# Reordering the prologue, the Mamba slots and the lagging router of a four-layer kernel

## The edit

Prologue: the first quarter of the tokens is loaded ahead of the parameters; their statistics come before the weight copies; VectorE normalises all of them, where ScalarE did the first four tiles; the transposes `pe_A` and their copies are spread over the prologue, and none is left in the first slot. The wait of TensorE for the parameters moves to the end of the prologue.

Slots: VectorE's third tap of the second convolution group goes behind `yg`. The router's choice (R2) goes to the end of VectorE's second slot, and rank and scatter (R3) to the first slot of the next step, a lag of one more slot; what is left is done after the last slot. The rank uses the bank of `ygT` instead of that of `out`. The router writes `prob`, `onehot` and `pos` in place, without copies.

```diff
@@ router
-        R = router_stage(... rows_free=rows_free,
+        R = router_stage(... rows_free=rows_free, direct=True, rank_bank=b[6],
-            pe_wait_rank=lambda pe, s: pe.wait_ge(x_done, after(min(2 * s + 3, NT))))
+            pe_wait_rank=lambda pe, s: pe.wait_ge(ygT_done, after(min(2 * s + 4, NT))))
...
-        v.tensor_copy(r["prob"][:, bass.ds(2 * s, 2)], top[:, :]).then_inc(noted, 1)
-        v.tensor_copy(r["onehot"][:, bass.ds(2 * s, 2), :], hot[:, :, :]).then_inc(noted, 1)
+        if not direct:
+            v.tensor_copy(r["prob"][:, bass.ds(2 * s, 2)], top[:, :]).then_inc(noted, 1)
+            v.tensor_copy(r["onehot"][:, bass.ds(2 * s, 2), :], hot[:, :, :]).then_inc(noted, 1)
@@ pe_ygT, pe_out
+            if t == 0 and s > 1:
+                pe.wait_ge(R["ranks_read"], R["rank_read"](s - 2))
...
-            else:
-                pe.wait_ge(R["ranks_read"], R["rank_read"](s - 1))
@@ pe_before
             pe_xbc(pe, 0, 1)
+            pe_A(pe, 2)
             pe_xbc(pe, 0, 2)
+            pe_A(pe, 3)
             pe_cums(pe, 0)
+            pe_A(pe, 4)
             pe_csT(pe, 0)
-            pe_A(pe, 2)
+            pe_A(pe, 5)
             pe_xt(pe, 0, 0)
             pe_cb(pe, 0, 0)
-            pe_A(pe, 3)
+            pe_A(pe, 6)
+            pe_xbc(pe, 1, 0)
+            pe_A(pe, 7)
             pe_z(pe, 0, 0)
-            pe_xbc(pe, 1, 0)
-            pe_A(pe, 4)
             pe_xbc(pe, 1, 1)
-            pe_A(pe, 5)
+            pe_dt(pe, 1)
+            pe.wait_ge(par_done, 2 + KI)
@@ pe_slot
-            if (s, t) == (0, 0):
-                pe_A(pe, 6)
             if more:
                 pe_xt(pe, *following)
                 pe_cb(pe, *following)
+            if t == 0 and s > 1:
+                R3(pe, s - 2)
...
-            if t and s:
-                R3(pe, s - 1)
@@ act_setup, act_before
-            act.wait_ge(par_loaded, 16 * 7)
-            act.activation(neg_a[:, :], neg_a[:, :], ACT.Exp).then_inc(par_done, 1)
             for i in (0, 2, 4):
                 act.wait_ge(win_ps, i + 1)
                 act_copy_win(act, i)
+            act.wait_ge(par_loaded, 16 * 7)
+            act.activation(neg_a[:, :], neg_a[:, :], ACT.Exp).then_inc(par_done, 1)
...
-            act_xn(act, 0)
-            act_xn(act, 1)
@@ dve_before
-            dve_stats(v, 0, 4)
-            dve_shift(v)
+            dve_xn(v, 0)
+            dve_xn(v, 1)
             dve_stats(v, 4, 8)
             dve_stats(v, 8, 12)
+            dve_stats(v, 12, 16)
+            dve_par(v)
             dve_dt_head(v, 0)
+            dve_xn(v, 2)
             dve_conv(v, 0, 0)
             dve_dt(v, 0)
+            dve_xn(v, 3)
             dve_conv(v, 0, 1)
-            dve_stats(v, 12, 16)
+            dve_xn(v, 4)
             dve_conv(v, 0, 2)
-            dve_xn(v, 2)
-            dve_xn(v, 3)
-            dve_xn(v, 4)
+            dve_xn(v, 5)
+            dve_xn(v, 6)
+            dve_xn(v, 7)
+            dve_conv(v, 1, 0)
             dve_M(v, 0, 0)
-            dve_xn(v, 5)
-            dve_conv(v, 1, 0)
-            dve_xn(v, 6)
@@ dve_slot_0, dve_slot_1, dve_end
             dve_y2(v, s, 0)
-            if ahead:
-                dve_conv(v, n, 1, (0,))
             dve_state(v, s, 0)
             dve_yg(v, s, 0)
+            if s > 1:
+                R["dve"][3](v, s - 2)
             if s == 0:
                 dve_dt_head(v, 1)
             if ahead:
+                dve_conv(v, n, 1, (0,))
                 dve_conv(v, n, 2)
...
-            if s:
-                R2(v, s - 1)
-            else:
+            if s == 0:
                 dve_dt(v, 1)
...
             if s:
-                R3(v, s - 1)
+                R["dve"][2](v, s - 1)
...
+            R3(v, NS - 2)
             dve_x(v, NS - 1, 1)
@@ pool_slot
-            if t == 0 and s > 1:
-                R4(g_, s - 2)
             if n < NS:
                 pool_mask(g_, n, t)
+            if t == 0 and s > 1:
+                R2(g_, s - 2)
+            if t and s > 1:
+                R4(g_, s - 2)
...
-            if t and s:
-                R2(g_, s - 1)
             pool_rs(g_, s, t)
-            if t and s:
-                R3(g_, s - 1)
+            if t == 0 and s > 1:
+                R3(g_, s - 2)
@@ queues
             def _(act):
+                load_x(act, 0)
...
                 v.wait_ge(c["ready"], 3)
+                dve_stats(v, 0, 4)
                 dve_setup(v)
...
-                g_.wait_ge(par_loaded, 16 * 7)
```

More of the change, by code:

```diff
@@ L153, in router_stage @@
 def router_stage(m, c, w, x, r, slots_in, tag, bank, x_wait, pe_wait_x, pe_wait_rank,
-                 last_rows=None, last_rows_free=None, rank_bank=None, rows_of=None, rows_free=None):
+                 last_rows=None, last_rows_free=None, rank_bank=None, rows_of=None, rows_free=None, direct=False):
     ident, tri_le, ones = c["ident"], c["tri_le"], c["ones"]
@@ L177, in router_stage @@
     NR, HOT, PLACE = 11, 7, 8
+    top_of, hot_of, pos_of = (
+        (lambda s, kept=kept, now=now: kept[:, 2 * s:2 * s + 2] if direct else now)
+        for kept, now in ((r["prob"], top[:, :]), (r["onehot"], hot[:, :, :]), (r["pos"], pos[:, :])))
     flat = lambda ap: ap.rearrange("p t e -> p (t e)")
@@ L203, in pe_R3 @@
         pe.wait_ge(cum_done, at(s, 2, 1))
-        pe.matmul(rank_bank[:, 0:2 * E], tri_le[:, :], flat(hot[:, :, :]), start=True, stop=False)
+        pe.matmul(rank_bank[:, 0:2 * E], tri_le[:, :], flat(hot_of(s)), start=True, stop=False)
         pe.matmul(rank_bank[:, 0:2 * E], ones[:, :], flat(r["cum"][:, :, :]), start=False, stop=True).then_inc(rank_ps, 1)
@@ L274, in dve_R2 @@
         step(v.reciprocal(flat(sig[:, :, :]), flat(er[:, :, :])))
-        step(v.tensor_reduce(top[:, :], sig[:, :, :], AX.X, ALU.max))
-        step(v.tensor_tensor(eq[:, :, :], sig[:, :, :], by_expert(top[:, :]), ALU.is_equal))
+        step(v.tensor_reduce(top_of(s), sig[:, :, :], AX.X, ALU.max))
+        step(v.tensor_tensor(eq[:, :, :], sig[:, :, :], by_expert(top_of(s)), ALU.is_equal))
         step(v.tensor_tensor(eq[:, :, :], eq[:, :, :], by_tile(c["prio"][:, :]), ALU.mult))
@@ L279, in dve_R2 @@
         v.wait_ge(cum_done, after(2 * s))
-        step(v.tensor_tensor(hot[:, :, :], by_tile(c["prio"][:, :]), by_expert(best[:, :]), ALU.is_equal))
+        step(v.tensor_tensor(hot_of(s), by_tile(c["prio"][:, :]), by_expert(best[:, :]), ALU.is_equal))
         assert n[0] == HOT
-        v.tensor_copy(r["prob"][:, bass.ds(2 * s, 2)], top[:, :]).then_inc(noted, 1)
-        v.tensor_copy(r["onehot"][:, bass.ds(2 * s, 2), :], hot[:, :, :]).then_inc(noted, 1)
+        if not direct:
+            v.tensor_copy(r["prob"][:, bass.ds(2 * s, 2)], top[:, :]).then_inc(noted, 1)
+            v.tensor_copy(r["onehot"][:, bass.ds(2 * s, 2), :], hot[:, :, :]).then_inc(noted, 1)
     def dve_R3(v, s):
@@ L291, in dve_R3 @@
         assert n[0] == PLACE
-        step(v.tensor_tensor(place[:, :, :], place[:, :, :], hot[:, :, :], ALU.mult))
-        step(v.tensor_reduce(pos[:, :], place[:, :, :], AX.X, ALU.add))
+        step(v.tensor_tensor(place[:, :, :], place[:, :, :], hot_of(s), ALU.mult))
+        step(v.tensor_reduce(pos_of(s), place[:, :, :], AX.X, ALU.add))
         v.wait_ge(scatter_seen, after(s))
-        step(v.tensor_copy(pos_i[:, :], pos[:, :]))
+        step(v.tensor_copy(pos_i[:, :], pos_of(s)))
         assert n[0] == NR
-        v.tensor_copy(r["pos"][:, bass.ds(2 * s, 2)], pos[:, :]).then_inc(noted, 1)
+        if not direct:
+            v.tensor_copy(r["pos"][:, bass.ds(2 * s, 2)], pos[:, :]).then_inc(noted, 1)
     def pool_R0(g, s):
@@ L309, in pool_R2 @@
         g.wait_ge(cum_done, after(2 * s))
-        g.tensor_tensor(r["cum"][:, 1, :], r["cum"][:, 0, :], hot[:, 0, :], ALU.add).then_inc(cum_done, 1)
+        g.tensor_tensor(r["cum"][:, 1, :], r["cum"][:, 0, :], hot_of(s)[:, 0, :], ALU.add).then_inc(cum_done, 1)
     def pool_R3(g, s):
         g.wait_ge(rank_ps, after(s + 1))
-        g.tensor_tensor(r["cum"][:, 0, :], r["cum"][:, 1, :], hot[:, 1, :], ALU.add).then_inc(cum_done, 1)
+        g.tensor_tensor(r["cum"][:, 0, :], r["cum"][:, 1, :], hot_of(s)[:, 1, :], ALU.add).then_inc(cum_done, 1)
         wait_apart(g, passed_g, step_done, at(s, NR))
@@ L422, in mamba_phase @@
         stats, mv = sb("stats", [P, NT, 6]), sb("mv", [P, NT, 2])
-        veps, rstd, nmr = sb("veps", [P, NT]), sb("rstd", [P, NT]), sb("nmr", [P, NT])
+        veps, rstd = sb("veps", [P, NT]), sb("rstd", [P, NT])
         xn = [sb(f"xn{q}", [P, 2, D]) for q in range(2)]
@@ L458, in mamba_phase @@
         cs_out, csb_in = sem("cs_out"), [sem(f"csb_in{q}") for q in range(2)]
-        (stats_done, mv_done, veps_done, rstd_done, nmr_done, xn_done, xnT_ps, xnT_done, xbc_ps, xpre_done, tap0_done, conv_step,
+        (stats_done, mv_done, veps_done, rstd_done, xn_done, xnT_ps, xnT_done, xbc_ps, xpre_done, tap0_done, conv_step,
```

(60 more changed lines are left out.)

## The computation

```python
x = L0_attn_a_u
x = x + mamba(layernorm(x), ...)
x = x + moe(layernorm(x), ...)      # sigmoid router, top 1 of 8 experts
x = x + griffin(layernorm(x), ...)
x = x + moe(layernorm(x), ...)

# mamba
zxbcdt = u @ W_in.T                 # z | xBC | dt
xBC = silu(causal_conv4(xBC) + conv_b)
dt = softplus(dt + dt_bias); dA_cs = cumsum(dt * A)
y = y_diag + y_off + Dp * xc        # inside a chunk, from the carried state, skip term
yg = rmsnorm(y * silu(z)) * norm_w
out = yg @ W_out.T
# moe
route = sigmoid(x @ router_w); max_ind = argmax(route); max_prob = route[max_ind]
out = down(silu(gate(x)) * up(x)) of expert max_ind, times max_prob
```

## Where the time went without the edit

| | |
|---|---|
| median of 3 runs | 951.82 us (951.45 to 954.05) |
| profiled execution, its span | 951.95 us, 950.2 us |
| busy TensorE (matmul), VectorE, ScalarE, GpSimd | 748.6, 429.7, 374.6, 262.5 us |
| stretch 25 to 60 us: TensorE busy, granted clock | 22.21 of 35 us, 0.74 |
| stretch 150 to 175 us: TensorE busy, granted clock | 22.37 of 25 us, 0.99 |

### Its profile

How to read it: one execution, slowest core, us unless ns; L and a number is a source line. 1 busy time by engine, 2 the same in 40 slices (tenths; PEclk the granted TensorE clock), 3 DMA queues, 4 the chain that set the end, 5 groups by cost and what they waited for, 6 DMA issues and landing times. The chain is left out here.

```text
span 950.2 us, 12953 instructions
## 1 busy us (share of the span) xinstructions
PE 748.6 (79%) x3296; PEld 554.7 (58%) x3297; DVE 429.7 (45%) x1094; ACT 374.6 (39%) x802; POOL 262.5 (28%) x441
## 2 busy tenths in 40 slices
PE   2589898988978279999643788988897947999970
PEld 2467677676755136666432677877776733666640
DVE  1745666667564312222133476767756441222212
ACT  1565657666662112222224445653465301222210
POOL 2122343444443282000032343345430220000005
PEclk9768899999999589999966899999999966999995
DMA  5790511101110251111100000000010010111115
GB/s 168 231 349 1 180 56 51 42 21 56 56 51 12 82 174 44 44 44 44 39 22 12 11 12 12 23 11 22 11 23 1 12 59 30 44 45 47 45 39 177
DMA packets 42575, 57.16 MB, mean 60 GB/s; under 512 B 7065, under 2 KB 33185, under 8 KB 42529
## 3 DMA queue, kind: packets, MB, share of 16 engines
q1 hardware_dynamic: 25776, 35.35, 11.4%
q0 software_dynamic: 4512, 12.61, 4.5%
q10 hardware_dynamic: 12240, 8.68, 2.9%
HBM read 39.38 MB, written 17.24 MB: 60 GB/s over the span
## 5 line engine op out<-in xcount | busy, mean ns | idle before, releaser
L1627 PE MATMUL gb<-g_x1nT,g_up_W 128*128 128x256 f32 x384 | 89.4, 391 | 6.0 <-ACT g_x1nT L1723 6.0
L1435 DVE TENSOR_TENSOR f_h<-f_sg,f_b 128x512 f32<-128x512 f32 x42 | 28.9, 688 | 142.4 <-PE f_b L1394 142.4
L1394 PE MATMUL f_b<-gate,f_xT 128*128 x168 | 88.4, 652 | 3.2 <-ACT f_xT L1415 2.1
L1627 PEld LDWEIGHTS gb<-g_x1nT,g_up_W 128*128 128x128 f32 x384 | 73.7, 195 | 17.9 <-ACT g_x1nT L1723 5.8
L1409 PE MATMUL f_b<-down,f_hT 128*128 x336 | 79.7, 380 | 1.9 <-DVE f_hT L1437 1.9
L1394 PE MATMUL f_b<-up,f_xT 128*128 x168 | 80.1, 600 | 0.0
L1409 PEld LDWEIGHTS f_b<-down,f_hT 128*128 128x128 f32 x336 | 60.6, 190 | 8.9 <-issue 2.4
L952 DVE SCALAR_TENSOR_TENSOR mb<-xpre,conv_w,mb 128x256 f32<-128x256 f32 x144 | 59.7, 481 | 4.0 <-ACT mb L749 3.9
L1437 DVE COPY f_hT<-f_b 128x512 f32<-128x512 f32 x42 | 29.1, 692 | 68.2 <-PE f_b L1401 68.2
L1420 ACT ACTIVATE f_sg<-f_b 128x512 f32<-128x512 f32 x42 | 25.1, 597 | 87.3 <-PE f_b L1394 87.3
L1394 PEld LDWEIGHTS f_b<-up,f_xT 128*128 128x128 f32 x168 | 32.9, 196 | 42.4 <-issue 42.4
(11 more groups left out here) (346 smaller groups left out, 1547.1 us busy)
## 6 DMA issues: line engine op xcount, KB each, us to landing
down<-csd SPq DMA_DIRECT2D x16, 512.0 KB, 3.7
f_xin<-slots_in SPq DMA_DIRECT2D x46, 128.0 KB, 2.0
slots_out<-f_y ACTq DMA_DIRECT2D x42, 128.0 KB, 1.7
gate<-in_L_ffn_gate_w_dram SPq DMA_DIRECT2D x1, 4096.0 KB, 15.3
up<-in_L_ffn_up_w_dram SPq DMA_DIRECT2D x1, 4096.0 KB, 15.8
slots_out<-zeros SPq DMA_DIRECT2D x1, 3200.0 KB, 14.1
down<-in_L_ffn_down_w_dram SPq DMA_DIRECT2D x1, 3072.0 KB, 14.7
x<-in_L_attn_a_u_dram ACTq DMA_DIRECT2D x4, 512.0 KB, 10.5
```

Of the source, the lines that this page charges most:

```text
L1394: last = pe.matmul(bank[:, :], xT[:, k, :], w[name][:, bass.ds(ex, 1), k, :].rearrange("p a f -> p (a f)"), start=(k == 0), stop=(k == KD ...
L1435: v.tensor_tensor(h[:, :], sg[:, :], b[2][:, :], ALU.mult).then_inc(h_done, 1)
L1627: last = pe.matmul(up_banks[f % 3][:, half * ST:(half + 1) * ST], w[name][:, k, f * P:(f + 1) * P], x1nT[:, k, :], start=(k == 0), stop=(k ...
```

## A guess before measuring

TensorE, working in program order, was taken to bound the Mamba stage through its waits. From 951.8 us, 7.5 for the prologue and 0.5 for the slots and last router steps were subtracted: about 943.8 us, from 937 to 951.

## Measured

The edit cost 1.2% of the run time.

The changed kernel takes 964.52 us (963.91 to 967.05, four runs) against 952.93 us for the kernel before, run beside it: a ratio of 1.0122, with a 95% interval of 1.0088 to 1.0156. It is slower by 11.6 us, where 943.8 us was forecast.

A forecast was written before the change was run, and what follows sets the result against it.

The forecast's parts named there:

- What is gained at yg is largely lost at the copy: Steady slots: yg 0.87 us a slot sooner, mostly lost at ygT's later copy; 0.5 us for all slot effects.
- the strongest way to the other side: Slots: late tap holds back silu and ygT's copy, 15 us over six pairs, near 959 us; slower by over 0.3%: 0.10.
- The prologue, a gain of 7.5 us: Ahead of the first slot: two TensorE waits shortened or removed, together some 7.5 us, all on the path.
- TensorE's first wait: Prologue: TensorE's 7.26 us until the first normalised tokens came from ScalarE; 3 to 4 us expected back.
- The second wait should go whole: Prologue, just before the first slot: 4.03 us for a token transpose queued behind ScalarE's exponentials, expected to vanish.
- The last router steps behind the last slot about cancel.: After the last slot: the leftover router steps about cancel, counted within 0.5 us for all slot effects.

## Review

### Why the prediction was wrong

It forecast 943.8 us, from 937 to 951, with 0.80 on faster; the kernel before takes 952.9 us and the changed one 964.5 us. The main cause is the place of one convolution tap. The change takes the third tap of the second convolution group on VectorE behind the state and yg, so that yg comes sooner; but the silu that reads the tap stands on ScalarE ahead of the silu of z, the router's transposed rows and the copy of ygT, all of which then wait, and TensorE's `out` with them. With the tap alone put back the changed kernel takes 936.7 us, 27.8 us less; with the late tap alone in the old kernel that one rises from 953.9 to 967.8 us.

- **"What is gained at yg is largely lost at the copy", a gain of 0.5 us for all slots.** This step failed. The prediction had yg come 0.87 us a slot sooner by the late tap and set that against a later copy of ygT, as if the two about cancelled. It named the other outcome too, as the strongest way to the other side (2.5 us a pair, near 959 us), but gave it no weight in the sum. The two do not cancel, because `out` waits for ScalarE's queue, which the tap's silu opens, and not for yg: in a first slot of the kernel before ScalarE works without a gap from that silu (235.38 us) to the copy of ygT (237.44), so a yg that comes sooner has little to bring, and a tap that comes later holds up the whole queue. In the trace of the change TensorE waits up to 2.4 us in a first slot for the router's rows, and in the same slot the copy of ygT starts 2.15 us later than with the tap put back. Nor does the loss end with the wait: behind it the granted clock of TensorE is 0.57 over 4 us, where it is 1.00 with the tap back. The pair of slots there takes 31.10 us against 27.28, 3.8 us more; the copy's 2.15 us taken off, about 1.7 us are left for the clock. From the first to the last residual sum the tap costs 24.6 us by the traces. The Trainium skill, in TensorE: Matmul & The Clock Gate, section "HAM oscillation — how this bites in real kernels", describes a loop in which a wait for a transfer sends the engine back to the lower clock in every pass. This trace agrees, behind a shorter wait and one for ScalarE: the granted clock is 0.57 here and 1.00 without the wait, behind the same matmuls.
- **A large gain that the sum left out.** In the kernel before, GpSimd waited up to 1.7 us in the first slot for the scattered router rows, ahead of the mask; that stood in the waits as 8.4 us in five slots, and the prediction took no notice of it. GpSimd is busy for only 28% of the span; but the router's statistics stood behind the mask, VectorE's shift behind those, and `M` and yg behind the shift. With this wait alone moved behind the second slot's mask, the old kernel takes 933.2 us in place of 953.9, and 14.8 us of that gain lie ahead of the expert stage. The Trainium skill, in DMA: Bandwidth & Descriptors, section "Anatomy of one DMA — SWDGE (gpsimd) path", gives such a transfer a fixed cost of about 2.0 us, most of it the receipt of the write; here 2.66 us lie between the start of the second scatter's issue and the end of the wait (226.28 to 228.94 us), so the trace agrees roughly with the total; what part of it is the receipt no run shows. The change moves the same wait, and it is gone from its trace. So the late tap's loss of 26.1 us up to the expert stage stands against a gain of 14.8 us from the rest of the change (that stage starts at 319.3 us with the tap put back and at 334.1 in the kernel before); no run undoes the scatter's wait in the changed kernel, so how much of these 14.8 us is its own there is not shown.
- **The prologue, a gain of 7.5 us.** Of TensorE's first wait, for normalised tokens, 3 to 4 us were to come back, and the first transposes did come earlier by 4.1 us (21.50 against 25.62). "The second wait should go whole", the 4.03 us just before the first slot, failed: the transposes were moved out from behind ScalarE's exponentials, but the copy of the last one was left behind them, behind a wait of 5.28 us for GpSimd, and the 48 small `dt` matmuls, which need it, were put ahead of the first slot. TensorE waited 8.46 us, then took 10.4 us for them at a granted clock of 0.50, and the first residual sum came 3.3 us later. With that one copy moved ahead of the exponentials it comes at 77.14 us in place of 85.64 in the kernel before, a gain of 8.5 us, so that the size forecast was near for an order that the change did not have. It comes in another way, though: the first slot starts only 2.1 us earlier than in the kernel before, and the other 6.4 us are gained inside it, where the `dt` matmuls (5.97 us) no longer stand. The changed kernel then takes 952.1 us, 12.4 us less.
- **"The last router steps behind the last slot about cancel."** Off by little: the expert stage starts 25.1 us behind the last residual sum and not 23.9. GpSimd now issues the two scatters of the step before (321.05 to 323.37 us) ahead of the last statistics, and the shift that needs these starts 4.2 us behind that sum and not 2.9.

With the tap back and the copy early, the changed kernel takes 928.2 us. The two faults are nearly separate: up to the expert stage their repair gains 26.1 and 12.5 us alone and 37.4 us together.

### What to carry to other kernels

When an instruction is put later on one engine, follow its reader on the other engine and everything that stands behind that reader in that engine's order; the consumer that is hurt need not use the moved result at all. An engine that is busy for a quarter of the time can still set the pace if a wait for a transfer stands at the head of a chain of small steps that end in the critical one, so the waits of idle engines are worth a look for what is queued behind them. If work is spread over a prologue, every half of it has to be moved, the copies as well as the matmuls.

### What the runs showed of the hardware

TensorE fell towards the lower of its two clocks behind gaps of some 2 us: in the kernel before the granted clock was 1.00 from 233 to 239 us, with gaps of 1.95 and 0.36 us in it, and 0.57 over the next 4 us. Over 4 us from 0.4 us behind the start of `out` it was 0.50 to 0.70 in six of seven first slots of the change, and 1.00 in six of seven with the tap put back. So the removal of a gap gave back more than the wait: 3.8 us of a pair of slots for a copy that came 2.15 us earlier, and 3.3 us (30.60 to 27.30) where the wait for yg fell by 1.65.

A tiny instruction of VectorE was stretched to the end of an instruction of GpSimd: the shift of 128x2 elements took 1.01 us (231.03 to 232.04) beside GpSimd's product of the state (230.98 to 232.01), 0.56 us in the change, where it started halfway through that product (236.94 to 237.50 beside 236.44 to 237.48), and 0.16 us behind the last slot, with GpSimd idle.

The stretch from the first expert transpose to the end, the same program in all eight kernels, took between 610.8 and 619.3 us in their profiles, and the first residual sum came at 88.92 and at 91.43 us in two kernels whose program is the same up to there (the change, and the change with the rank steps put behind the tap). Why, no run shows. A time that differs by 5 us is better read at a mark in the trace ahead of the stages that weren't touched.
